# Two attention ends reordered: text half first, the output's bias behind the weighings, the first half's turns in the tail

**Profiler page.** The page is one execution under the profiler, slowest core; times in us unless marked ns, Lnnn a source line. Parts: engine busy times, 40 slices in busy tenths (PEclk is TensorE's granted clock), DMA queues, the critical chain, the costliest instruction groups (busy, mean ns, idle before and its releaser), DMA issues. The chain is left out here.

```text
span 97.7 us, 2388 instructions; the slowest of 8 cores (96.8 to 97.7 us)
## 1 busy us (share of the span) xinstructions
PE 88.9 (91%) x928; PEld 78.7 (80%) x928; DVE 63.4 (65%) x176; ACT 57.2 (59%) x133; POOL 45.0 (46%) x71
## 2 busy tenths in 40 slices
PE   5999999999999869899999998989999999999920
PEld 5997988888877657788878885869999999998910
DVE  5732447999448965439987424432899788798570
ACT  3225355987124929257899471217985998886000
POOL 4799899994000242059999991050000033200520
PEclk9999999999999999999999999999999999999995
DMA  1989999995000000000000000000000000000001
GB/s 39 216 243 299 291 326 330 336 352 215 13 3 7 3 0 0 0 0 0 0 7 0 7 0 0 0 0 0 7 0 0 0 0 0 7 3 0 0 0 54
DMA packets 2671, 6.74 MB, mean 69 GB/s; under 512 B 719, under 2 KB 1616, under 8 KB 2276
## 3 DMA queue, kind: packets, MB, share of 16 engines
q1 hardware_dynamic: 2308, 6.32, 21.0%
q10 hardware_dynamic: 288, 0.19, 0.9%
q0 software_dynamic: 64, 0.08, 0.4%
HBM read 6.46 MB, written 0.13 MB: 67 GB/s over the span
## 5 line engine op out<-in xcount | busy, mean ns | idle before, releaser
L272 PE MATMUL BK<-zeros 128*128 128x256 f32 x104 | 20.0, 329 | 2.5 <-DVE zeros L1002 1.2
L866 DVE TENSOR_REDUCE mxs<-BK 128x2 fp32r<-128x512 f32 (+1 forms) x28 | 17.6, 685 | 5.2 <-PE BK L332 2.9
L272 PEld LDWEIGHTS BK<-zeros 128*128 128x128 f32 x104 | 16.1, 220 | 3.5 <-DVE zeros L1002 1.2
L709 ACT ACTIVATE P<-BK 128x512 f32<-128x512 f32 (+1 forms) x28 | 14.3, 580 | 3.6 <-PE BK L378 3.6
L730 ACT ACTIVATE P<-BK,late 128x256 f32<-128x256 f32 x32 | 12.6, 481 | 1.6 <-PE BK L466 1.6
L989 DVE TENSOR_TENSOR stacks_sb<-P,stacks_sb 128x512 fp32r<-128x512 f32 x16 | 10.9, 692 | 1.6 <-ACT stacks_sb L736 1.0
L1115 POOL TENSOR_TENSOR w1l<-w1raw,w1h 128x1024 fp32r<-128x1024 f32 x4 | 9.4, 2376 | 3.4 <-DVE lo_q L852 3.4
L482 PE MATMUL BK<-stacks_sb,w2h 128*128 128x256 f32 x32 | 9.5, 298 | 0.1
L357 PE MATMUL BK<-stacks_sb 32*128 32x128 f32 (+1 forms) x112 | 9.5, 282 | 0.1
L1115 POOL TENSOR_TENSOR w2l<-w2raw,w2h 128x1024 fp32r<-128x1024 f32 x4 | 9.4, 2386 | 0.0
L462 PE MATMUL BK<-hi_k,w1h 128*128 128x256 f32 x32 | 9.1, 285 | 0.1
(11 more groups left out here) (221 smaller groups left out, 204.3 us busy)
## 6 DMA issues: line engine op xcount, KB each, us to landing
w1raw<-in_w SPq DMA_DIRECT2D x2, 1024.0 KB, 10.7
w2raw<-in_w SPq DMA_DIRECT2D x1, 2048.0 KB, 17.7
late<-in_late SPq DMA_DIRECT2D x1, 472.0 KB, 5.8
wkv<-in_kv SPq DMA_DIRECT2D x1, 320.0 KB, 8.8
wqo<-in_qo SPq DMA_DIRECT2D x1, 320.0 KB, 9.3
wkv<-in_kv SPq DMA_DIRECT2D x1, 256.0 KB, 4.5
wqo<-in_qo SPq DMA_DIRECT2D x1, 256.0 KB, 5.0
cin<-in_ctx ACTq DMA_DIRECT2D x1, 128.0 KB, 3.1
```

Source lines behind the costliest of these rows:

```text
L272: pe.matmul(dst, zeros[:, 0:128], zeros[:], start=start, stop=True, skip_group_check=True)
L709: act.activation(P[:, at:at + len(ts) * w], bank(kbank(2 * n + j), 0, len(ts) * w), ACT.Exp, scale=SCALE).then_inc(s["exp_sb"], 1)
L866: dve.tensor_reduce(mxs[l][:, q, at:at + len(ts)], BK[:, QBANKS[l][n][j]].rearrange("p (h k) -> p h k", k=keys), AX, ALU.max).then_inc(s[" ...
```

**Timings so far.**

| | us |
|---|---|
| time, median of 3 runs | 99.65 (99.6 to 99.66) |
| the profiled execution, its own time | 99.52 |
| its span on the slowest core (core 1) | 97.7 |
| spans of the 8 cores | 96.8 to 97.7 |

**Reference program.**

```python
x = x + tanh(g_xattn[0]) * L0_xattn(layernorm(x), ctx)   # trinity mask, 16 heads of 8
x = x + tanh(g_ffn[0])   * L0_ffn(layernorm(x))          # quantized to fp6 blocks of 32
x = x + tanh(g_xattn[1]) * L1_xattn(layernorm(x), ctx)   # key bias and padding mask
x = x + tanh(g_ffn[1])   * L1_ffn(layernorm(x))          # 8 experts of 512, top 2, layer norm

# an attention, for each head
scores = qh @ kh.T * d ** -0.5        # + mask or key bias
attn = softmax(scores)
out = (attn @ vh).reshape(N, C) @ Wo + bo
```

**Patch.** In layer 0, half 1 is weighed completely first, then half 0; the bias products of the output stand between the turn of half 1 and that of half 0, and VectorE adds the bias to the residual behind both divisions. The stacking of the next keys' rows (`stack_rows("k", 1, (0, 1))`) moves behind the projections, and BIASES[0] and one warming target get other PSUM banks. In layer 1 both turns of half 1 move behind all weighings, as do its division, projection and residual add; the two warming matmuls "on" there are gone. VectorE and ScalarE follow the same order.

```diff
--- before.py
+++ after.py
@@ -189,7 +189,7 @@
         KMAIN = [bank(2), bank(5)]
         VALUES = [bank(5), bank(6, S)]
 
-        TURNED_BV, BIASES = bank(6), [bank(7, 0, 128), bank(2, S, 128)]
+        TURNED_BV, BIASES = bank(6), [bank(6, 0, 128), bank(2, S, 128)]
 
         TURN = {0: {1: bank(2, 0, 128), 0: bank(7, 0, 128)}, 1: {1: bank(7, 0, 128), 0: bank(1, 0, 128)}}
         Y = {0: {1: bank(0, 0, 128), 0: bank(1, 0, 128)}, 1: {1: bank(5, 0, 128), 0: bank(6, 0, 128)}}
@@ -223,7 +223,7 @@
 
         def turn_of(l, q):
 
-            return 1 + q if l == 0 else 4 - q
+            return 2 * l + 2 - q
 
 
         QUANT_STEPS = 8
@@ -531,32 +531,32 @@
             pe.wait_ge(s["neg_set"], 2)
             for n in range(1, 6):
                 scores(0, n)
+
             pe.wait_ge(s["exp_sb"], 8)
             weigh(0, 1, 0)
+            weigh(0, 1, 1).then_inc(s["weighed_ps"], 1)
+            pe.wait_ge(s["exp_sb"], 12)
+            weigh(0, 0, 0)
+            weigh(0, 0, 1).then_inc(s["weighed_ps"], 1)
+            turn_weighed(0, 1)
             pe.wait_ge(s["qo0_in"], 16)
             bias_of_output(0)
-            pe.wait_ge(s["exp_sb"], 12)
-            for tp in range(2):
-                last = weigh(0, 0, tp)
-            last.then_inc(s["weighed_ps"], 1)
-            weigh(0, 1, 1).then_inc(s["weighed_ps"], 1)
-
             turn_weighed(0, 0)
+
+            pe.wait_ge(s["kv1_in"], 16)
+            turn_on(0, 1)
+            project("k", 1, KMAIN[1], ctxT)
+            turn_on(0, 0)
+            project_on(0, 1)
+            pe.wait_ge(s["wdq_sb"], 1)
+            pe.transpose(bank(4, 0, 128), wdq[:], ident).then_inc(s["wdT_ps"], 1)
+            keep_warm("on", bank(3))
+            project_on(0, 0)
+            pe.wait_ge(s["biased_sb"], 1)
+            values(1)
             pe.wait_ge(s["kb_row"], 1)
             pe.wait_ge(s["place_set"], 3)
             stack_rows("k", 1, (0, 1))
-            turn_weighed(0, 1)
-            pe.wait_ge(s["kv1_in"], 16)
-            pe.wait_ge(s["qo0_in"], 16)
-            turn_on(0, 0)
-            project("k", 1, KMAIN[1], ctxT)
-            project_on(0, 0)
-            turn_on(0, 1)
-            pe.wait_ge(s["wdq_sb"], 1)
-            pe.transpose(bank(4, 0, 128), wdq[:], ident).then_inc(s["wdT_ps"], 1)
-            keep_warm("on", bank(6))
-            project_on(0, 1)
-            values(1)
             pe.wait_ge(s["wdT_sb"], 1)
             stack_rows("k", 1, (2, 3))
             pe.wait_ge(s["hi_k"], 2)
@@ -612,18 +612,17 @@
             weigh(1, 1, 0).then_inc(s["weighed_first_ps"], 1)
             weigh(1, 1, 1).then_inc(s["weighed_ps"], 1)
             scores(1, 6)
-            turn_weighed(1, 1)
             scores(1, 7)
-            turn_on(1, 1)
             pe.wait_ge(s["exp_sb"], 24)
             weigh(1, 0, 0)
             pe.wait_ge(s["exp_sb"], 28)
             weigh(1, 0, 1).then_inc(s["weighed_ps"], 1)
-            project_on(1, 1)
+            turn_weighed(1, 1)
             turn_weighed(1, 0)
             keep_warm("divide", bank(3))
+            turn_on(1, 1)
             turn_on(1, 0)
-            keep_warm("on", bank(3))
+            project_on(1, 1)
             project_on(1, 0)
 
             keep_warm("last", bank(3))
@@ -766,9 +765,9 @@
                 exp_unit(0, n)
                 if n in (1, 2):
                     split_high(w1h, w1raw, n - 1, "w1_in0", 16, "w1h_sb")
-            for q in (0, 1):
+            for q in (1, 0):
                 weighed(0, q)
-            for q in (0, 1):
+            for q in (1, 0):
                 turned_on(0, q)
 
             high_part("k", 1, KMAIN[1])
@@ -800,8 +799,8 @@
                     weighed(1, 1)
                 if n in (1, 3):
                     split_high(w2h, w2raw, 2 + n // 2, "w2_in", 16, "w2h_sb")
+            weighed(1, 0)
             turned_on(1, 1)
-            weighed(1, 0)
             turned_on(1, 0)
             gamma_beta = late[:, LATE_AT["gamma"][0]:LATE_AT["beta"][1]]
             act.activation(ggb[:].rearrange("p o d -> p (o d)"), gamma_beta, ACT.Copy, scale=gate[:, 3:4]).then_inc(s["ggb_sb"], 1)
@@ -829,9 +828,9 @@
 
                 return done(dve.bn_stats(stats[name][:, qt], src))
 
-            def spread(name, n, src=None):
-
-                for qt in range(2):
+            def spread(name, n, src=None, order=(0, 1)):
+
+                for qt in order:
                     dve.wait_ge(s["dve_step"], n[qt])
                     done(dve.bn_aggr(mv[name][:, qt], stats[name][:, qt]))
                 settle()
@@ -1026,21 +1025,18 @@
             def attended(l, dst, g, res, signal, name):
 
                 n = [0, 0]
-                order = (0, 1) if l == 0 else (1, 0)
-                divide(l, order[0])
+                for q in (1, 0):
+                    divide(l, q)
                 if l == 0:
-                    divide(l, order[1])
-                for k, q in enumerate(order):
+
+                    add_bias(0, xin, 0)
+                for k, q in enumerate((1, 0)):
                     add_gated(dst, Y[l][q], g, res, q, "y_ps", 2 * l + k + 1, signal)
-                    if (l, k) == (1, 0):
-                        divide(l, order[1])
                     dve.wait_ge(s[signal], k + 1)
                     n[q] = moments(name, dst[:, q], q)
-                spread(name, n, dst if l == 0 else None)
+                spread(name, n, dst if l == 0 else None, (1, 0))
 
             dve.wait_ge(s["gates_sb"], 1)
-
-            add_bias(0, xin, 0)
             attended(0, x1, 0, xin, "x1_sb", "lnf")
             dve.wait_ge(s["normed_sb"], 4)
             for _ in zip(*(fp6(xn["lnf"][:, qt].rearrange("p (n k) -> p n k", k=32), qt * NB, xd[:, qt * NB:qt * NB + NB], "xd_sb")
```

**Predicted.** The prediction took a serial chain, not one engine's load, to set the end around the attentions' ends. From 99.65 us it took 0.7 for layer 0 (0.65 and 0.4 gained, 0.35 paid) and 0 for layer 1: 98.95 us, between 98.6 and 99.45.

**Outcome.** The edit saved 1.1% of the run time.

| | before | after |
|---|---|---|
| time, median | 99.66 us | 98.47 us (98.38 to 98.75) |
| ratio, 95% interval | | 0.9885 (0.9863 to 0.9907) |
| profiled execution, its own time | 99.52 us | 98.55 us |
| span of the slowest core; of the 8 cores | 97.7; 96.8 to 97.7 us | 96.8; 95.5 to 96.8 us |
| busy PE, DVE, ACT, POOL (us) | 88.9, 63.4, 57.2, 45.0 | 87.9, 63.5, 57.3, 45.0 |

The kernel became 1.19 us faster. The 99.66 us is the median of four executions, one of which took 101.52 us in a slower state of the chip and is left out of the ratio.

The account below looks back on a forecast made before the run.

Parts of the forecast that it names:

- the 0.35 us charged for the bias at its new place: Layer 0: bias products between the two turns and bias add behind the divisions cost together about 0.35 us.
- the sum of 0 for the second attention (layer 1): End of layer 1: earlier weighings and the piled-up add and statistics count 0 together, within 0.15 us either way.
- That a serial chain, not an engine's load, sets the end there: Ends of the attentions: a serial chain from weighing to layer norm sets the end; layer 0's 0.7 us reach it.
- Taking the bias products from between the weighings, 0.65 us: Layer 0, TensorE: the output's bias holds the remaining weighings from 24.59 to 25.24; 0.65 us comes off the last weighing.
- the prediction had about 0.75: Layer 0, VectorE: it starts dividing about 0.75 us earlier, having sat idle 1.54 us until 27.45 before.
- Another 0.4 us from what stood ahead of the second half's turns: Layer 0: putting the stacking matmuls and first half's projection behind the second half's turns gains an estimated 0.4 us.
- a gain of 0.15 us and a cost that cancels it: Layer 1: weighings end about 0.15 us earlier, but first residual add and statistics then stand ahead of the last add.
- The cost feared: Layer 1: first residual add and statistics (0.35 and 0.28 us), before in slack, now precede the last residual add.
- The strongest way that the prediction gave to a slower kernel: Bias add cancels layer 0's gain, layer 1's pile costs 0.3 us or more: 99.95 us; chance of slower 0.08.

**Why the prediction was right in direction and short in size.**

The prediction was 98.95 us (98.6 to 99.45), the time is 98.47. The main cause of the gain is the end of the first attention (layer 0), which became 1.09 us shorter (7.87 to 6.78 us from its first weighing to the next norm), and with that part alone the kernel took 98.63 us. Of the steps of the prediction, two failed: the 0.35 us charged for the bias at its new place, which measured 0.07, and the sum of 0 for the second attention (layer 1), which measured 0.25 us of gain. Beside them, the new order of the two halves of the queries had no term. Times in brackets below are positions in core 1's timelines.

1. *That a serial chain, not an engine's load, sets the end there, and that all won in it reaches the end: right.* The fp6 stage behind it kept its 6.59 us, and the kernel with layer 0's part alone took 98.63 us against 99.74, a ratio of 0.9896 (0.9867 to 0.9925).

2. *Taking the bias products from between the weighings, 0.65 us: right.* Alone (with the stacking matmuls and the bias add moved too) it gave 0.66 us: the weighings went from 3.18 us (23.80 to 26.98) to 2.52. In the kernel with the whole change the first division starts 0.77 us earlier, counted from the first weighing (3.65 to 2.88 us); the prediction had about 0.75.

3. *Another 0.4 us from what stood ahead of the second half's turns: the size was right, and nearly all of it is one exchange.* With the second half's second turn put ahead of the first half's projection, and nothing else, the stretch lost 0.38 us. In the kernel before that turn had its input at 28.66 and began at 29.17, because the projection ahead of it, at 28.85, waited for ScalarE's copy. The Trainium skill, page "PSUM — Partial Sum Buffer", section "Engine vs sequencer instructions", says that matmuls start and complete in program order; these rows agree, as the exchange in the list alone moved the turn by 0.42 us (0.51 to 0.09 us after its input).

4. *0.35 us paid for the bias at its new place: this is the main step that failed.* Without the bias altogether, the new kernel's stretch from the first weighing to the norm was only 0.07 us shorter. The two products of TensorE run mostly while ScalarE copies the second half, which TensorE would wait for anyway: the turn behind them starts 0.21 us after the copy and without them 0.14, and that 0.07 is made up for before the second half's next turn. The add of 0.47 us runs in a wait of VectorE that is 0.42 us longer still. What is left of the cost lies at the first residual add, which starts 0.11 us after its projection with the bias add ahead of it and 0.05 without; the cause of that stays open. The prediction gave no row from which the 0.35 us follow, and looked for no wait that the moved pieces fall into. With 0.07 in place of 0.35 its own sum for layer 0 would have been 0.65 + 0.4 - 0.07 = 0.98 us.

5. *The order of the halves had no term in the sum.* With the text half first the weighings end 0.12 us earlier (2.40 us in the new kernel against 2.52 with only the bias and the stacking matmuls moved), since the half that needs the last exponentials comes last. The four pieces give the whole: 0.66 + 0.38 + 0.12 - 0.07 = 1.09 us, where the prediction had 0.65 + 0.4 - 0.35 = 0.7. The order of the halves wasn't changed alone in any kernel, so its 0.12 us is read from the rows and is not measured at the norm.

6. *Layer 1: a gain of 0.15 us and a cost that cancels it, in sum 0: wrong in both sizes, and the second step that failed.* The sum is 0.25 us from the variance of the norm behind the fp6 stage to that of the norm behind the attention, and layer 1's part alone gave 24.69 us in place of 24.95 and a ratio of 0.9963 (0.9948 to 0.9978). The gain is 0.24 us at the last exponential: ScalarE's wait of 0.34 us between the last two groups of exponentials is gone, as TensorE's last scores and the subtraction of their maxima no longer wait behind a turn. The cost feared, the first residual add and statistics ahead of the last add, is 0.06 us or less: the last add starts 0.09 us after its projection is through (61.26 to 61.35), where before it took 0.03 (62.19 to 62.22). The statistics are issued 0.38 us after the add and the next add 0.21 us after them, less than their 0.29 us. The last 0.06 us of the stretch are the aggregation, which now takes the half that is ready first: from the last statistics to `veps` it is 0.55 us (61.72 to 62.27), before 0.61 (62.61 to 63.22).

7. *The place in the tail matters.* With the text half's two turns of layer 1 behind the scores but still ahead of and between the weighings, the exponentials ended early all the same, and layer 1's stretch grew from 24.95 to 25.19 us: the second block of weighings stood ready from 57.80 and began at 58.34. In the tail the turns fall into waits, those of the copy and of the division.

The strongest way that the prediction gave to a slower kernel was that the bias add holds up the residual adds of the first attention until nothing is gained there, and that the add and statistics piled up in the second cost 0.3 us or more. It didn't occur: VectorE was through with the bias add 0.42 us before it began the first residual add, of which at most the 0.07 us above is lost, and the pile in the second attention cost 0.06 us or less.

Added up, 1.09 and 0.25 us are 1.34 us, while the whole time fell by 1.19 (0.93 to 1.37 by the interval). The difference lies within what the untouched parts vary by; no part of the change was seen to cost it.

**What to carry to other kernels.**

A piece moved into a serial chain cost here little more than what it overhung the wait at its new place (0.07 us for two products and an add), so for each moved piece look for the neighbour's copy or division that the engine waits for there, and charge next to nothing if it fits. In a list that is worked off in order, the costly thing (0.38 us here) was an instruction that waits for another engine while a ready one stands behind it; look for pairs of two halves where the second's input is ready before the first's, and exchange them first. Compare stretches between fixed points of the two traces rather than whole times: here the stretches of the two attentions agreed within 0.05 us over eight cores in every kernel, where whole times differ by some tenths.

**What the runs showed of the hardware that was not expected.**

Two VectorE instructions on different data, of which neither waits for the other, started closer than the length of the first: in the new kernel the statistics at 61.14 last 0.29 us, and the next residual add starts at 61.35, 0.21 us after. Its projection was through 0.09 us earlier; in the first attention, with 0.14 us there, the distance is 0.21 us as well (29.46 to 29.67). Where the second needs the result of the first, as the statistics at 61.14 need the add at 60.76 of 0.35 us, 0.38 us lie between the starts. A chain's sum made of lengths alone is therefore, here, a little too long for independent neighbours.
